# One offset register behind each addition, and evictions of count matrices spread over four tiles, in a two-layer graph network kernel

**Trace summary.** One profiled execution on the slowest core, in us unless ns is written; L12 is line 12 of the kernel. 1 busy time (PEld: TensorE's weight loads), 2 busy tenths in 40 slices (PEclk: granted clock), 3 DMA queues, 4 the chain that ended last, 5 costly groups with the idle time before them and its releaser, 6 DMA issues.

```text
span 1390.8 us, 26010 instructions
## 1 busy us (share of the span) xinstructions
PE 1188.1 (85%) x6968; PEld 1034.6 (74%) x6969; DVE 662.5 (48%) x2436; ACT 501.1 (36%) x434; POOL 968.5 (70%) x1030
## 2 busy tenths in 40 slices
PE   2889888889799898989895888888999878889998
PEld 2667666768787787878784888877877777777786
DVE  5655646546444443444433445454435544454342
ACT  5889867655324443222211000032331112121314
POOL 5667766657677676767736777777777777777775
PEclk9899999999869999999995999977999988997999
DMA  7633343443433333334329455333433433343334
GB/s 267 216 92 103 102 145 90 142 137 103 147 111 115 112 116 109 115 109 116 111 59 347 139 188 169 106 106 116 121 113 109 117 112 115 113 117 115 119 112 127
DMA packets 74181, 180.07 MB, mean 129 GB/s; under 512 B 17455, under 2 KB 39565, under 8 KB 72836
## 3 DMA queue, kind: packets, MB, share of 16 engines
q0 software_dynamic: 48384, 132.19, 32.3%
q1 hardware_dynamic: 25732, 47.07, 9.9%
HBM read 160.75 MB, written 14.95 MB: 126 GB/s over the span
## 4 chain that ended last, share of the span: by engine, by line
PE 56%; issue 9%; DVEq 4%; ACT 3%; DVE 3%; DMA 1%; ACTq 1%; POOLq 0%
PE bank L526 24%; PE bank L515 19%; PE bank L554 6%; ACT packed L644 3%; DVEq L1017 3%; PE bank L488 2%; DVE sums L882 2%; PE bank L492 2%; DMA rows<-hidden,src_now 1%; PE bank L619 1%; DVE onehot L878 1%; PE bank L495 1%; PE bank L539 1%; ACTq L639 0%; PE bank L482 0%
## 5 line engine op out<-in xcount | busy, mean ns | idle before, releaser
L526 PE MATMUL bank<-onehot,rows 128*128 128x96 f32 x4032 | 629.0, 299 | 135.4 <-DVE sums L882 69.3
L526 PEld LDWEIGHTS bank<-onehot,rows 128*128 128x128 f32 x4032 | 604.1, 213 | 189.0 <-issue 90.3
L882 DVE TENSOR_TENSOR sums<-sums,bank 128x192 f32 x1028 | 362.9, 353 | 699.8 <-PE bank L526 493.6
L397 POOL DMA_INDIRECT rows<-in_x_dram,src_now x504 | 477.8, 948 | 226.3 <-PE bank L526 107.6
L397 POOL DMA_INDIRECT rows<-hidden,src_now x504 | 477.8, 948 | 180.9 <-issue 104.2
L515 PE MATMUL bank<-weights,packed 128*125 128x256 f32 x1216 | 308.9, 393 | 28.3 <-ACT packed L644 28.3
L878 DVE TENSOR_SCALAR onehot<-bank,key_now 128x96 f32<-128x96 f32 x1012 | 313.7, 311 | 4.5 <-issue 3.0
L515 PEld LDWEIGHTS bank<-weights,packed 128*125 128x125 f32 x1216 | 219.5, 193 | 59.0 <-ACT packed L644 32.9
L703 ACT ACTIVATE sums<-sums,hot_step 128x1921 bf16<-128x1921 int16 x121 | 221.6, 1897 | 46.6 <-PE bank L539 37.5
L554 PE MATMUL bank<-sums 128*128 128x192 f32 (+1 forms) x800 | 193.1, 351 | 12.9 <-DVE sums L882 12.9
L644 ACT ACTIVATE packed<-sums 128x1000 f32 (+1 forms) x76 | 149.0, 2008 | 128.6 <-DVE sums L882 92.1
(11 more groups left out here) (76 smaller groups left out, 253.0 us busy)
## 6 DMA issues: line engine op xcount, KB each, us to landing
pair_dram<-sums SPq DMA_DIRECT2D x5, 1920.0 KB, 7.2
sums<-pair_dram SPq DMA_DIRECT2D x5, 1920.0 KB, 8.6
rows<-in_x_dram,src_now POOLq DMA_INDIRECT x504
rows<-hidden,src_now POOLq DMA_INDIRECT x504
weights<-in_L_gnn_W_dram SPq DMA_DIRECT2D x16, 256.0 KB
sums<-sums SPq DMA_DIRECT2D x4, 850.0 KB, 7.2
own<-in_x_dram SPq DMA_DIRECT2D x20, 125.0 KB
hidden<-result SPq DMA_DIRECT2D x20, 125.0 KB
```

The source lines that it names most:

```text
L397: return pool.indirect_dma_start(out=rows[:, buf, :], out_offset=None, in_=table, in_offset=bass.IndirectOffsetOnAxis(ap=index, axis=0))
L526: mm = pe.matmul(to[:, h, :], rows[:, buf, h * P:(h + 1) * P], onehot[:, oh, :], start=True, stop=True)
L882: return dve.tensor_tensor(part, part, to, ALU.add)
```

**Timings so far.**

| | before |
|---|---|
| median of three runs (lowest to highest) | 1388.57 us (1388.55 to 1391.7) |
| profiled execution | 1392.83 us, span 1390.8 us |
| granted TensorE clock, mean | 0.911 |
| TensorE busy | 1188.1 us (85%) |
| VectorE busy | 662.5 us (48%) |
| GpSimd busy | 968.5 us (70%) |
| ScalarE busy | 501.1 us (36%) |
| longest shares of the chain that ended last | TensorE 56%, "issue" 9%, VectorE's sequencer 4% |

**Reference program.**

```python
def _rgcn_layer(x, W, self_w, b, src, dst, edge_type, num_nodes):
    xW = jnp.einsum('ni,rio->rno', x, W)
    msg = xW[edge_type, src]
    agg = jax.ops.segment_sum(msg, dst, num_segments=num_nodes)
    return agg + x @ self_w + b

h = jax.nn.relu(_rgcn_layer(x, W1, self_w1, b1, src, dst, edge_type, N_NODES))
out = _rgcn_layer(h, W2, self_w2, b2, src, dst, edge_type, N_NODES)
return _layernorm(x + out, axis=-1)   # (y - mean) / sqrt(var + 1e-5)
```

**Change tried.** VectorE loads one offset into one of two registers right behind each addition, for the next tile, where it loaded sixteen at once ahead of every sixteenth addition. The four chunks of a count matrix are evicted behind the additions of four consecutive tiles, the first of them one tile earlier, where all four stood behind one addition. The first stretch of the schedule of hot work is 24 slots long, where it was 22, which moves the later ones by two.

```diff
--- before.py
+++ after.py
@@ -30,7 +30,7 @@
     LT = TILES // LP
     RING = 12
     BODY = 4 * RING
-    LOAD = 16
+    LOAD = 1
     OH = 4
     AHEAD = 2
     PIECES = 6
@@ -69,7 +69,7 @@
     assert all(a % RING == 0 and a % OH == 0 and a + n * BODY == COLD for a, n in zip(MIXED, LOOPS))
 
 
-    LENGTHS = [22, 86, 43, 37, 35, 20]
+    LENGTHS = [24, 86, 43, 37, 35, 20]
     GAP = 3
     FIRST = 3
     tile_of = [STARTS[g] + i for g in GROUPS for i in range(SIZES[g])]
@@ -97,7 +97,8 @@
     units_at = [[[u for u, s in enumerate(unit_slot[layer]) if s == slot] for slot in range(MIXED[layer])]
                 for layer in range(2)]
     spots_at = [[b for b, s in enumerate(build_slot) if s - 2 == slot] for slot in range(MIXED[0])]
-    evac_at = [[n for n in range(len(GROUPS)) if build_slot[ends[n] - 1] + 2 == slot] for slot in range(MIXED[0])]
+    evac_at = [[(n, i) for n in range(len(GROUPS)) for i in range(CHUNKS) if build_slot[ends[n] - 1] + 1 + i == slot]
+               for slot in range(MIXED[0])]
     hot_adds_at = [[[q for q in range(PAIRS) if unit_slot[layer][(q + 1) * UNITS - 1] + 1 == slot]
                     for slot in range(MIXED[layer])] for layer in range(2)]
 
@@ -788,6 +789,7 @@
             dve.memset(zero[:, :], 0.0).then_inc(s_zero, 1)
             dve.memset(ones[:, :], 1.0).then_inc(added, A0)
             dve.memset(src_col[:, TILES:LISTED], 0).then_inc(s_ends, 1)
+            dve.memset(offset_row[:, TILES:TILES + LOAD], 0).then_inc(s_ends, 1)
             dve.memset(key_col[:, TILES:LISTED], 0).then_inc(s_ends, 1)
             dve.memset(eps[:, :], EPS).then_inc(s_eps, 1)
             dve.memset(minus_one[:, :], -1.0).then_inc(s_eps, 1)
@@ -819,7 +821,7 @@
 
             tabulate_src()
             dve.wait_ge(s_tables, LT)
-            dve.wait_ge(s_ends, 2)
+            dve.wait_ge(s_ends, 3)
             stage(src_col, src_now, 0, 0).then_inc(staged, 1)
 
             dve.wait_ge(s_typ, 16)
@@ -897,21 +899,24 @@
                 dve.tensor_scalar(spot[:, b % PR, :], ps_iota[:, :], hot_spot[:, t:t + 1], None,
                                   ALU.is_equal).then_inc(spotted, 1)
 
-            def evacuate(n):
+            def evacuate(n, i):
                 q, g = n // 2, n % 2
-                if g == 0 and q >= 2:
+                if g == 0 and q >= 2 and i == 0:
                     dve.wait_ge(densed, q - 1)
                     dve.wait_ge(pair_out[q % 2], 16 * (q // 2))
-                for i in range(CHUNKS):
-                    dve.wait_ge(shifted, CHUNKS * n + i + 1)
-                    dve.scalar_tensor_tensor(out=pairs[q % 2][:, i * KC:(i + 1) * KC, g, :],
-                                             in0=turned[i][:, 0:CC].rearrange("p (k c) -> p k c", k=KC), scalar=0.5,
-                                             in1=later[:, i * CC:(i + 1) * CC].rearrange("p (k c) -> p k c", k=KC),
-                                             op0=ALU.mult, op1=ALU.subtract).then_inc(evacuated, 1)
+                dve.wait_ge(shifted, CHUNKS * n + i + 1)
+                dve.scalar_tensor_tensor(out=pairs[q % 2][:, i * KC:(i + 1) * KC, g, :],
+                                         in0=turned[i][:, 0:CC].rearrange("p (k c) -> p k c", k=KC), scalar=0.5,
+                                         in1=later[:, i * CC:(i + 1) * CC].rearrange("p (k c) -> p k c", k=KC),
+                                         op0=ALU.mult, op1=ALU.subtract).then_inc(evacuated, 1)
 
             at = dve.alloc_register("at")
             hot_at = dve.alloc_register("hot_at")
-            offs = [dve.alloc_register(f"offset{j}") for j in range(LOAD)]
+            offs = [dve.alloc_register(f"offset{j}") for j in range(2 * LOAD)]
+
+            def load_offsets(half, t):
+                regs = offs[half % 2 * LOAD:(half % 2 + 1) * LOAD]
+                dve.reg_load(regs, offset_row[0:1, bass.ds(t, LOAD)])
 
             def add_hot(layer, q, adds):
                 dve.wait_ge(densed, layer * PAIRS + q + 1)
@@ -936,6 +941,7 @@
                 for t in range(AHEAD):
                     dve.wait_ge(multiplied, M0 + T0 - OH + t + 1)
                     make_onehot(t, key_now[:, 0, t:t + 1]).then_inc(hot, 1)
+                load_offsets(0, HOT)
                 wait_clear(layer)
                 hot_adds = layer * 2 * PAIRS
                 for j in range(MIXED[layer]):
@@ -948,17 +954,16 @@
                     if layer == 0:
                         for b in spots_at[j]:
                             spot_tile(b)
-                    if j % LOAD == 0:
-                        some = min(LOAD, MIXED[layer] - j)
-                        dve.reg_load(offs[:some], offset_row[0:1, HOT + j:HOT + j + some])
                     dve.wait_ge(multiplied, M0 + T0 + j + 1)
                     dve.wait_ge(added, A0 + T0 + j)
                     if hot_adds:
                         dve.wait_ge(hot_added, hot_adds)
-                    add(product(0, j), dve.snap(offs[j % LOAD], min_val=0, max_val=LIM)).then_inc(added, 1)
+                    add(product(0, j), dve.snap(offs[j % (2 * LOAD)], min_val=0, max_val=LIM)).then_inc(added, 1)
+                    if j % LOAD == 0:
+                        load_offsets(j // LOAD + 1, HOT + j + LOAD)
                     if layer == 0:
-                        for n in evac_at[j]:
-                            evacuate(n)
+                        for n, i in evac_at[j]:
+                            evacuate(n, i)
                     for q in hot_adds_at[layer][j]:
                         add_hot(layer, q, A0 + T0 + j + 1)
                         hot_adds += 2
@@ -1013,12 +1018,12 @@
 
                         dve.wait_ge(multiplied, BODY * c + (M0 + T0 + MIXED[layer] + i - OH + 1))
                         make_onehot(i % OH, key_now[:, g % 2, i % RING:i % RING + 1]).then_inc(hot, 1)
+                        dve.wait_ge(multiplied, BODY * c + (M0 + T0 + MIXED[layer] + j + 1))
+
+                        dve.wait_ge(added, BODY * c + (A0 + T0 + MIXED[layer] + j))
+                        add(product(1, j), dve.snap(offs[j % (2 * LOAD)], min_val=0, max_val=N * R)).then_inc(added, 1)
                         if j % LOAD == 0:
-                            dve.reg_load(offs[:LOAD], offset_row[0:1, bass.ds(c * BODY + (HOT + MIXED[layer] + j), LOAD)])
-                        dve.wait_ge(multiplied, BODY * c + (M0 + T0 + MIXED[layer] + j + 1))
-
-                        dve.wait_ge(added, BODY * c + (A0 + T0 + MIXED[layer] + j))
-                        add(product(1, j), dve.snap(offs[j % LOAD], min_val=0, max_val=N * R)).then_inc(added, 1)
+                            load_offsets(j // LOAD + 1, c * BODY + (HOT + MIXED[layer] + j + LOAD))
                         if j % RING == RING - 1:
                             buf = (G0 + j // RING) % 2
                             stage(src_col, src_now, buf, c * (BODY // RING) + (G0 + j // RING + 2)).then_inc(staged, 1)
```

**Predicted.** It took GpSimd's back-to-back gathers, 1.25 us each, as the limit to the gain. From 1388.6 us it took 40 us for layer 0 (about 60% of 67.5 us of idle TensorE) and 3 for layer 1: 1346 us, between 1326 and 1368.

**Effect.** New time over old: 0.970, so faster.

| | before | after |
|---|---|---|
| median (lowest to highest) | 1390.1 us (1388.6 to 1392.8) | 1349.2 us (1346.2 to 1350.0) |
| profiled execution, span | 1390.8 us | 1344.1 us |
| layer 0, mixed stretch (from 26 us to the loop) | 373.8 us | 320.9 us |
| layer 0, loop to the end of the layer | 330.0 us | 340.4 us |
| layer 1, first gather to the end | 657.3 us | 653.1 us |

The ratio of after to before is 0.970, with a 95% interval of 0.9676 to 0.9723. The last three lines are cut at the start of the loop (399.8 and 346.9 us) and of layer 1's gathers (733.5 and 691.0). They add up to the difference of the spans: -52.9 + 10.4 - 4.2 = -46.7 us. The profiled executions are the slowest of four before and the fastest of four after, so this is about 6 us more than the 40.9 us between the medians.

A forecast was written before the change was run, and what follows sets the result against it.

The forecast's parts named there:

- The limit by GpSimd: Gathers run back to back at 1.25 us, leaving layer 1 some 4 us to give and layer 0 some 66.
- The price of one register: On VectorE, a one-register load behind each addition costs about 0.2 us (3.1 / 16) and runs while the addition executes.
- A tile in the loop: Even with a dynamic address, a tile costs VectorE some 1.0 us, under the 1.25 us of the gathers.
- The rival: One-register loads cost a fixed 0.58 us, 292 us in layer 0; VectorE limits, kernel near 1405 us; chance of slower 0.07.
- layer 0 as one sum: TensorE's idle time over layer 0, 47.2 + 4.5 + 15.8 = 67.5 us, of which about 40 us is gained.
- the share of 60%: About 60% of TensorE's 67.5 us of idle time in layer 0, 40 us, is taken as gain.
- The spread evictions: In layer 0's mixed stretch, which keeps some waits, they help a little; no size of their own given.

**Why the prediction came out near, and which of its steps failed.**

**The main cause of the outcome.** The kernel went from 1390.1 to 1349.2 us because VectorE no longer stands in long pieces in the mixed stretch of layer 0. That stretch fell from 373.8 to 320.9 us. In the kernel before, a load of sixteen registers held VectorE for 3.61 us; with only two product banks there, TensorE ran dry behind it. With the load moved behind the addition but still in one piece, the kernel took 1392.3 us; with single loads and the old evictions it took 1362.2; with the spread evictions and the longer first stretch of the schedule as well, 1349.2. Such a stall and its end, after one of the longest of these loads (up to 5.08 us), in the timeline of the kernel before (start, duration, [idle before]):

```profile
304.61 0.58 PE L526 MATMUL bank<-onehot,rows 128*128 128x96 f32 x4
...
306.87 0.35 DVE L882 TENSOR_TENSOR sums<-sums,bank 128x192 f32 x1 [4.43 <-issue]
...
307.37 0.90 PE L526 MATMUL bank<-onehot,rows 128*128 128x96 f32 x4 [1.82 <-DVE sums L882]
```

TensorE waits 1.82 us for the addition, and the next tile's matmuls then take 0.90 us instead of 0.58.

**The limit by GpSimd: held.** The prediction said that gathers at 1.25 us a step leave layer 1 some 4 us to give, whatever VectorE does. Layer 1's gathers took 629.0 us instead of 633.7. In all seven kernels, whatever was done to the loads and evictions, they stayed between 628.6 and 634.0. In layer 0 the mixed stretch now runs at this step too, with no gather starting after more than 0.3 us of idle time, which is why it stops at 320.9.

**The price of one register: right in kind.** 0.2 us was the estimate, and the sequencer takes 0.304, part of it under the addition. What VectorE loses shows in the distance from one addition to the next one-hot: 0.48 us in the loop after the change (486.25 to 486.73) where it was 0.27 before (537.16 to 537.43), and 0.38 in layer 1's mixed stretch, where no address has to be computed (880.21 to 880.59). A tile in the loop was put at 1.0 us of VectorE and took 0.77 where nothing else held it up (486.25 to 487.02, one addition to the next), under the 1.25 us of a gather. The rival, a fixed 0.58 us per load that makes VectorE the limit, fell with that. The Trainium skill, in "Runtime: NRT & Kernel Launch", section "Instruction fetch mechanics", gives about 200 ns per register also for bulk loads, where it speaks of loads that the runtime injects. The load of sixteen comes near it, with 3.61 / 16 = 0.226 us per register; a single one takes 0.304, half as much again.

**The step that failed: layer 0 as one sum.** The prediction added up 67.5 us of TensorE's waits over all of layer 0, 13.3 us of the loop among them, and took 60% of them, 40 us. It had no term for the speed of the matmuls and none for the loop's longer code. By the profiled executions the layer did give 42.5 us, but as -52.9 in the mixed stretch and +10.4 in the loop. The errors nearly cancelled: that 1346 us came within 4 us of the measured 1349.2 is in part luck.

- *The mixed stretch was sized too small.* TensorE's idle time there fell by 31 of 53.3 us, 58%, so the share of 60% held for it. But its 1940 matmuls also took 22 us less, at a granted clock of 0.97 instead of 0.90, and the sum held idle time alone. Right after the stall shown above, from 307.6 to 311.0 us, the granted clock was 0.51, the lower of TensorE's two levels; much of such time went with the stalls. By an estimate, about 6 of the 22 us lie at the end of the stretch: before, 65 matmuls took 14.7 us at a granted 0.50 in its last 17.1 us, with no wait above 1.4 us, and after, 12 took 3.07 us at 0.52 in its last 4.9 us, so about 7.3 and 1.5 us of low clock. What lowered the clock there was not tested.
- *The spread evictions were put at "a little".* With the longer first stretch of the schedule, but with the loads as before, they took the kernel from 1388.0 to 1379.9 us. On top of single loads the two were worth 11 us of the mixed stretch. Four evictions in a row are a block of 2.35 us on VectorE, of the same kind as the loads, and one such block left TensorE idle for 2.21 us.
- *The loop's code was not priced.* Each load in the loop has an address that depends on the pass, so three loads became 48, each with a register operation beside it. From layer 0's second pass on, the kernel before fetched one instruction packet in all. After the change it fetched five on every pass, and TensorE's waits for one-hots in the loop rose from 13.3 to 25.6 us. The queue of instruction packets, from the loop's second pass to the end of layer 0 (packets, MB, share), before (466 to 729 us) and after (412 to 686 us):

```profile
q14 instruction: 1, 0.01, 0.0%
```

```profile
q14 instruction: 20, 0.16, 0.2%
```

At each turn from the end of the first pass on, VectorE now stands before it can make the next one-hot, and TensorE with it (timeline of the kernel after):

```profile
485.09 0.32 DVE L880 TENSOR_SCALAR onehot<-bank,key_now 128x96 f32<-128x96 f32 x1 [4.42 <-issue]
...
485.47 1.17 PE L527 MATMUL bank<-onehot,rows 128*128 128x96 f32 x4 [4.71 <-DVE onehot L880]
```

Before, TensorE's one-hot wait at such a turn (at 537.30) was 1.59 us. A full pass of this loop grew from 65 to 68 us, although its two other loads of 3.6 us are gone. With sixteen registers at once again in the loops alone, the kernel took 1338.0 us; with single loads but bodies of 24 tiles, 1326.1, and in both no packet was fetched after the first pass of this loop. The Trainium skill, in "Runtime: NRT & Kernel Launch", section "Instruction fetch mechanics", says that a taken branch whose target is outside the two pages of instructions held at that time has to wait for a fetch of the target page. The five packets a pass with a stand at the turn, and none of either with half the body, agree with it; that layer 1's loop of the same length turned without a fetch is not explained by these runs.

**What to carry to other kernels.**

A stall counts by its length in one piece against the buffers that cover it: here some 307 us of register loads in pieces of 0.3 us cost far less than some 231 us in pieces of 3.6, and moving the long pieces from ahead of an addition to behind one gained nothing. When work is spread over an unrolled loop, count the instructions it adds there and look at the instruction queue's packets by pass; here a shorter body gave back what the longer code took and more. Sum a change stretch by stretch, each against its own limit, and expect a stall's removal to give back some matmul time beside the idle time.

**What was not expected of the hardware.**

- Instructions are fetched again on every pass of layer 0's loop (five packets of about 8 KB), but not in layer 1's loop of the same source, which fetched five in its first pass and none after 971 us. Why the two differ stays open; where each loop lies in the instruction stream was not varied.
- After the 4.71 us wait at the turn, eight matmuls of the transform took 2.98 us on the chain of waits, where the next eight took 1.75. The granted clock was 0.50 from 482.2 to 489.0 us, the lower of its two levels, and 1.00 from there to 540. Full passes of this loop have a granted clock of 0.95, where those of the kernel before, with a wait of 1.59 us at the turn shown, had 1.00 from the second to the fourth.
- VectorE's busy time rose from 662.5 to 745.0 us although its additions sum to 363.0 us as before (362.9): a load between an addition and the next one-hot ends the overlap of their records (the one-hot started 0.27 us into an addition of 0.35, and now starts 0.48 after its start in the loop), so busy time alone would read as more work.
